# One joint block for the quantised projection and the state space part, mask addition on VectorE, and seven idle products ahead of two sets of transposes

### What does this kernel compute?

```python
# 2: quantised projection
w_fp8, w_scale = _quant_e4m3(weight)
x_fp8, x_scale = _quant_e4m3(x2d)
out = ((x_fp8 @ w_fp8.T) * (x_scale * w_scale)).astype(bfloat16)

# 3: state space part; h = 32 heads, n = 128 states, hd = 8
ssm_params = x @ Wx
B_ssm, C_ssm, delta_bias = ssm_params[..., :n], ssm_params[..., n:2*n], ssm_params[..., 2*n:]
gate = sigmoid(x @ Wg + bg)
delta = softplus(delta_bias[..., :, None] + B_ssm[..., None, :])
hst = exp(d_t * A) * hst + d_t * d_t          # scan over 1024 tokens
y = einsum('blhn,bln->blh', hs, C_ssm)
y_full = (y[..., None] + xg * Dp[None, None, :, None]).reshape(b, l, dm) * gate
return y_full @ Wo

# 4: causal attention (16 heads of 16) with rmsnorm, whose row maxima are taken first, then a gated MLP
scores = where(causal, q @ k.T / sqrt(HD), min); probs = softmax(scores)
```

### What was edited?

The two blocks become one: no barrier between them, one set of buffers (many of the projection's are laid into parts of x and of the state space buffers), and the logits of the first heads are issued right after the projection of the second chunk. B is kept in f32 and added by one f32 product per chunk in place of three bf16 ones. The gate's products and tanh move behind the logits of the last heads, and its affine step is folded into the last products (hence the factors 0.5). ScalarE, not VectorE, scales the quantiser's input. Seven f32 products that nobody reads are issued before `turn(0)` in the joint block and in `phase_qkv_second`. In the last attention VectorE adds the mask while it reduces (`tensor_tensor_reduce`, one per head).

```diff
+    NZ, NU, RQ = 3, 5, 2
+    SKIP_AT, GATES_IN, WARM_UP = 17, (2, 0), 7
...
+                def step_inputs(n):
+                    project(n, psD, 2 * N, 2 * N + SH, left, dl_ok)
+                    project(n, psB, 0, N, b_kept, b_ok)
...
+                def logits(q):
+                    z = psZ[q % NZ]
...
+                    if q >= NZ:
+                        pe.wait_ge(d_ok, q - NZ + 1)
...
+                    for ch in range(CPB):
+                        if q == 0:
+                            pe.wait_ge(b_kept, ch + 1)
+                        pe.matmul(z[:, ch, :], c.ident[:, :], B32[:, chunk(ch)], start=True, stop=False)
+                        if q == 0:
+                            pe.wait_ge(dp_ok, ch + 1)
+                        last = pe.matmul(z[:, ch, :], chosen, dp[:, chunk(ch)], start=False, stop=True)
+                    last.then_inc(z_ok, 1)
...
+                pe.wait_ge(o16_ok, CPB)
+                pe.wait_ge(x_ok, 1)
+                for _ in range(WARM_UP):
+                    pe.matmul(psO[:, 0, :], c.ident[:, :], wg[:, :, :].rearrange("p k n -> p (k n)"), start=True, stop=True)
                 turn(0)
-                projections(0)
+                step_inputs(0)
+                read_out_rows(0)
                 turn(1)
-                gates(0)
-                projections(1)
-                gates(1)
+                step_inputs(1)
+                pe.wait_ge(const_ok, 4)
+                logits(0)
+                logits(1)
+                read_out_rows(1)
+                logits(2)
+                logits(3)
+                for q in range(SH):
+                    if q + 4 < SH:
+                        logits(q + 4)
+                    if q % 2 == 0 and q > 0:
+                        read(q - 1)
+                    if q >= SH - 2:
+                        gates(q - (SH - 2))
+                read(SH - 1)
...
+                act.preload_act_table_set("exp_and_others")
+                act.wait_ge(bias_ok, 1)
+                for n in range(CPB):
+                    tanh(n)
...
+                    if q == SKIP_AT:
+                        add_skip(0)
...
                 gate(0)
-                split(1)
+                add_skip(1)
                 gate(1)
...
+                pe.wait_ge(x_ok, 1)
+                for _ in range(WARM_SECOND):
+                    pe.matmul(psQ[:, 0, :], c.ident[:, :], wq[:, :, :].rearrange("p k n -> p (k n)"), start=True, stop=True)
                 turn(0)
...
                     for h in range(heads):
                         last = pe.matmul(psM[t % 2][:, h * keys:(h + 1) * keys], Q[n][0:MR, h0 + h, s * P:(s + 1) * P],
-                                         K[n][0:MR, half, h0 + h, 0:keys], start=True, stop=not masked)
-                        if masked:
-                            last = pe.matmul(psM[t % 2][:, (h + 1) * keys - 2 * P:(h + 1) * keys], c.identb[:, :],
-                                             c.own_masks[:, 1, 2 * (s % 2):2 * (s % 2) + 2, :].rearrange("p m k -> p (m k)"), start=False, stop=True)
+                                         K[n][0:MR, half, h0 + h, 0:keys], start=True, stop=True)
...
+                        if diagonal:
+                            for h in range(heads):
+                                last = dve.tensor_tensor_reduce(masked[next(spares) % 6][:, 0:keys], psM[t % 2][:, h * keys:(h + 1) * keys], hidden[:, s % 2, CH - keys:CH],
+                                                                1.0, MASKED, ALU.add, ALU.max, mx[n % 2][:, half, h0 + h, s:s + 1])
```

More of the change, by code:

```diff
@@ L1 @@
+import itertools
 from contextlib import ExitStack
@@ L1516, in _, with phase_fp8_and_ssm, head_of @@
             dve.reciprocal(c.xscale[:, 1:2], c.xscale[:, 0:1])
-def phase_fp8_and_ssm_inputs(c, a, m):
+def phase_fp8_and_ssm(c, a):
     nc = c.nc
-    with ExitStack() as ctx:
-        oscale = sbuf(nc, ctx, "p4_oscale", [P, 1])
[L1525 to L1529, removed]
+    NZ, NU, RQ = 3, 5, 2
+    SKIP_AT, GATES_IN, WARM_UP = 17, (2, 0), 7
+    HALF = TPC * D // 2
+    def head_of(q):
+        return (q // 16) * 16 + 4 * (q % 4) + (q // 4) % 4
+    with ExitStack() as ctx:
+        wx, wg, bg = c.wx, c.wg, c.bg
+        B32 = sbuf(nc, ctx, "p4_B32", [P, S])
+        CT = sbuf(nc, ctx, "p4_CT", [P, S])
+        dp = sbuf(nc, ctx, "p4_dp", [3 * SH, S], BF16)
+        dm = sbuf(nc, ctx, "p4_dm", [SH, CH], BF16)
+        u = [sbuf(nc, ctx, f"p4_u{i}", [P, S]) for i in range(NU)]
+        st = [sbuf(nc, ctx, f"p4_st{i}", [P, S]) for i in range(NU)]
+        sq = [sbuf(nc, ctx, f"p4_sq{i}", [P, S]) for i in range(RQ)]
+        AT = sbuf(nc, ctx, "p4_AT", [P, SH])
+        skip = sbuf(nc, ctx, "p4_skip", [P, 2, KD])
+        pick = sbuf(nc, ctx, "p4_pick", [3 * SH, 2, SH])
+        sel = sbuf(nc, ctx, "p4_sel", [3 * SH, SH], BF16)
+        ones = sbuf(nc, ctx, "p4_ones", [P, 4, 4 * SHD])
+        oscale = sbuf(nc, ctx, "p4_oscale", [P, 1])
         sums = sbuf(nc, ctx, "p4_sums", [P, 2 * CPB, TPC, 6])
@@ L1537, in phase_fp8_and_ssm_inputs @@
         half = sbuf(nc, ctx, "p4_half", [P, TPC])
[L1538 to L1546, removed]
[L1547 to L1548 removed]
+        quant = weight_quantiser(c, ctx, "p4_")
+        spare = [c.x[:, TPB * D + i * S:TPB * D + (i + 1) * S] for i in range((BATCH - OWN) * TPB * D // S)]
+        v, bits, normed = spare[0:2], spare[2], spare[3:5]
+        q8 = [spare[5][:, n * HALF:(n + 1) * HALF].bitcast(BF16) for n in range(CPB)]
+        o16 = [u[3][:, n * HALF:(n + 1) * HALF].bitcast(BF16) for n in range(CPB)]
+        c16 = [u[4][:, n * HALF:(n + 1) * HALF].bitcast(BF16) for n in range(CPB)]
+        n16 = [st[4][:, n * HALF:(n + 1) * HALF].bitcast(BF16) for n in range(CPB)]
+        qT = st[3][:, 0:HALF].bitcast(BF16).rearrange("p (k t) -> p k t", k=KD)
+        dres = [st[2][0:SH, n * CH:(n + 1) * CH] for n in range(CPB)]
+        psT, psQB, psO, psCD = (psum(nc, ctx, f"p4_ps{n}", [P, CPB, CH]) for n in ("T", "QB", "O", "CD"))
+        psQ = psQB[:, 0, :].bitcast(BF16).rearrange("p (k t) -> p k t", k=KD)
+        psB, psC, psD = psQB[:, 1, :], psCD[:, 0, :], psCD[0:SH, 1, :]
+        psZ, psY = (psT, psQB, psCD), psO
+        w_in, const_ok = c.sem("p4_w_in"), c.sem("p4_const_ok")
+        w8_ok, bias_ok, v_ok, step_ok, q8_ok, q_turned, qT_ok, out_ok, o16_ok = (c.sem("p4_" + n) for n in ("w8_ok", "bias_ok", "v_ok", "step_ok", "q8_ok", "q_turned", "qT_ok", "out_ok", "o16_ok"))
         summed, stats_ok, rstd_ok, added = (c.sem("p4_" + n) for n in ("summed", "stats_ok", "rstd_ok", "added"))
@@ L1560, in xT, with chunk, whole @@
         def xT(n, k):
-            return m["xT"][:, n * KD * CH + k * CH:n * KD * CH + (k + 1) * CH]
+            return c.attn[:, n * KD * CH + k * CH:n * KD * CH + (k + 1) * CH]
+        def chunk(n):
+            return slice(n * CH, (n + 1) * CH)
+        def whole(z):
+            return z[:, :, :].rearrange("p c t -> p (c t)")
         with nc.Block() as block:
@@ L1625, in project @@
                     for k in range(KD):
-                        last = pe.matmul(ps[:, :], wx[:, k, lo:hi], xT(n, k), start=k == 0, stop=k == KD - 1)
+                        last = pe.matmul(ps, wx[:, k, lo:hi], xT(n, k), start=k == 0, stop=k == KD - 1)
                     last.then_inc(ok, 1)
[L1629 to L1632, removed]
+                def step_inputs(n):
+                    project(n, psD, 2 * N, 2 * N + SH, left, dl_ok)
+                    project(n, psB, 0, N, b_kept, b_ok)
@@ L1633, in projections, with read_out_rows @@
+                def read_out_rows(n):
                     project(n, psC, N, 2 * N, c_kept, c_ok)
                 def gates(n):
[L1637 to L1640, removed]
+                    pe.wait_ge(d_ok, SH - 2 + n)
                     for f in range(KD):
                         for k in range(KD):
-                            last = pe.matmul(psO[:, f, :], wg[:, k, f * P:(f + 1) * P], xT(n, k), start=k == 0, stop=k == KD - 1)
+                            last = pe.matmul(psZ[GATES_IN[n]][:, f, :], wg[:, k, f * P:(f + 1) * P], xT(n, k), start=k == 0, stop=k == KD - 1)
@@ new lines, in read @@
+                def read(q):
+                    r = (q // 4) % 4
+                    if q % 16 == 1 and q > 1:
+                        pe.wait_ge(y_taken, q // 16)
+                    pe.wait_ge(prod_ok, q + 1)
+                    for ch in range(CPB):
+                        for p in (q - 1, q):
+                            j = p % 4
+                            last = pe.matmul(psY[32 * j:32 * j + 32, ch, :], ones[:, r, :], st[p % NU][:, chunk(ch)],
+                                             start=r == 0, stop=r == 3)
+                    last.then_inc(read_ok, 2)
@@ L1680, in keep_projections, with keep_inputs @@
-                def keep_projections(n):
-                    cols = slice(n * CH, (n + 1) * CH)
+                    act.activation(c.attn[:, n * KD * CH:(n + 1) * KD * CH], whole(psT), ACT.Copy).then_inc(xT_ok, 1)
```

(122 more changed lines are left out.)

211 lines of the change are left out of this document (35 added, 176 removed).

### What did one profiled run look like?

One profiled execution on the slowest core, in us unless ns is written; L12 is line 12 of the kernel. 1 busy time (PEld: TensorE's weight loads), 2 busy tenths in 40 slices (PEclk: granted clock), 3 DMA queues, 4 the chain that ended last, 5 costly groups with the idle time before them and its releaser, 6 DMA issues. The chain is left out here.

```text
span 870.2 us, 11854 instructions; the slowest of 8 cores (864.6 to 870.2 us)
## 1 busy us (share of the span) xinstructions
PE 710.6 (82%) x4227; PEld 259.2 (30%) x4227; DVE 562.0 (65%) x1149; ACT 525.6 (60%) x577; POOL 93.1 (11%) x144
## 2 busy tenths in 40 slices
PE   2699899999999999995258676766448889999897
PEld 1232233322333232221123222212043423443335
DVE  4246448776776676677773999999856285760123
ACT  0197789888998899882214998879303404445210
POOL 1600001010100110121110000000023450000001
PEclk9789899999999999998559899899578958999889
DMA  5421511111111111000510000000001690000000
GB/s 139 78 59 50 159 59 52 54 57 42 58 39 49 47 54 43 1 1 1 165 45 2 0 1 0 1 0 2 0 5 55 180 195 2 2 2 2 1 0 24
DMA packets 43320, 37.49 MB, mean 43 GB/s; under 512 B 15112, under 2 KB 41096, under 8 KB 43236
## 3 DMA queue, kind: packets, MB, share of 16 engines
q1 hardware_dynamic: 40836, 34.20, 14.0%
q10 hardware_dynamic: 1648, 1.64, 0.7%
q0 software_dynamic: 768, 0.79, 0.4%
HBM read 19.13 MB, written 4.51 MB: 27 GB/s over the span
## 5 line engine op out<-in xcount | busy, mean ns | idle before, releaser
L1295 ACT ACTIVATE b_E<-b_psS,itau 128x1024 f32<-128x1024 f32 (+1 forms) x320 | 304.6, 1042 | 36.3 <-PE b_psS L1196 29.0
L1196 PE MATMUL b_psS<-b_Q,b_K 98*128 98x512 f16 (+3 forms) x768 | 170.3, 337 | 13.8 <-issue 5.9
L1218 PE MATMUL b_psO<-b_E,b_vx 128*9 128x512 f32 (+3 forms) x1536 | 161.9, 496 | 0.4 <-DVE b_E L1355 0.2
L1196 PEld LDWEIGHTS b_psS<-b_Q,b_K 98*128 98x128 f16 x768 | 58.5, 99 | 165.4 <-ACT b_E L1295 81.6
L1355 DVE TENSOR_TENSOR b_E<-b_E,visible 128x256 f32<-128x256 f32 (+1 forms) x160 | 78.8, 526 | 35.7 <-ACT b_E L1295 35.2
L1858 PE MATMUL p_psZ<-Bp,ident_bf 128*128 128x512 bf16 x192 | 61.7, 436 | 40.7 <-DVE p_u L1949 36.7
L2548 ACT ACTIVATE ao_E<-ao_psS 128x1024 f32<-128x1024 f32 (+2 forms) x48 | 42.3, 883 | 66.5 <-PE ao_psS L2484 66.5
L1969 DVE TENSOR_TENSOR_SCAN p_st<-p_st,p_sq 128x1024 f32<-128x1024 f32 x32 | 73.1, 2284 | 1.2 <-ACT p_sq L1910 1.2
L2562 DVE TENSOR_REDUCE ao_mx<-ao_psM 128x1 f32<-128x512 f32 (+1 forms) x80 | 54.2, 690 | 24.0 <-PE ao_psM L2499 15.1
L168 POOL TENSOR_SCALAR b_rstd<-b_stats 128x4 f32<-128x4 f32 (+1 forms) x26 | 11.9, 457 | 355.0 <-DVE b_stats L161 355.0
L1872 PE MATMUL p_psY<-p_st,p_ones 128*32 128x512 f32 x128 | 36.7, 701 | 12.2 <-DVE p_st L1976 12.2
(11 more groups left out here) (271 smaller groups left out, 946.7 us busy)
## 6 DMA issues: line engine op xcount, KB each, us to landing
b_Q<-b_qp SPq DMA_DIRECT2D x364, 32.0 KB
x<-in_x SPq DMA_DIRECT2D x3, 1024.0 KB, 6.8
b_K<-k SPq DMA_DIRECT2D x21, 128.0 KB
k<-p_k_parts SPq DMA_DIRECT2D x4, 384.0 KB, 3.0
x<-k SPq DMA_DIRECT2D x6, 192.0 KB
v<-p_vx ACTq DMA_DIRECT2D x2, 544.0 KB, 4.8
ao_V<-v SPq DMA_DIRECT2D x4, 272.0 KB, 5.4
x<-in_x SPq DMA_DIRECT2D x2, 512.0 KB, 5.5
```

The lines of the kernel that those rows point to most:

```text
L1196: last = pe.matmul(out[:, h, :], K[0:ROWS, b % 2, g, kt * P:(kt + 1) * P], Q[0:ROWS, qc, g * HG + h0 + h, q0:CH], start=True, stop=not diag)
L1218: last = pe.matmul(psO[s % 2][row:row + M, q0:CH], v, e[:, h, :], start=kt == 0, stop=kt == (qc + 1) * TPC - 1)
L1295: act.activation(view(E[t % E_RING], B_JOBS[t]), view(slot(("scores", t)), B_JOBS[t]), ACT.Exp, scale=c.itau[:, 2:3]).then_inc(e_ready, 1)
```

### How fast was the old version?

| | |
|---|---|
| median of 3 runs | 874.47 us |
| profiled execution, its own time | 872.1 us |
| span of the profiled core (slowest of 8) | 870.2 us |
| spans of the 8 cores | 864.6 to 870.2 us |
| busy PE, DVE, ACT, POOL | 710.6, 562.0, 525.6, 93.1 us |
| TensorE clock granted, mean of the span | 0.893 |

### What happened to the run time?

The kernel now needs 1.5% less time.

The changed kernel takes 861.18 us (median of 4 runs, 859.83 to 893.09) against 873.56 us before; the ratio is 0.9849, with a 95% interval of 0.9822 to 0.9876. It lies inside the range, and 0.3 us under the predicted 861.5 us. The ratio leaves out executions in which one die ran at a lower granted clock than the other; for the changed kernel that is the one of 893.09 us.

What follows compares the result with a forecast made beforehand. A PE, ACT and DVE chain was to bound the blocks' meeting, VectorE the state space loop, TensorE the last attention. Terms -9.5 + 1 + 4.5 - 2 - 1 - 6 = -13 us gave 861.5 us, range 853 to 870.

Steps and rivals of the forecast that it cites:

- The first logits: Where the two blocks meet: first head's logits ready near 466.5 instead of 476 us, 9.5 us less, no longer run cold.
- The first seven idle products: Warm-up before the first chunk's transposes in the joint block: only breaks even, delaying turn(0) by about what it saves.
- The loop: State space loop: the f32 identity product costs TensorE 0.4 us more a head; VectorE stays the limit; 1 us lost.
- The end of the loop: At the loop's end the gates' 16 passes (7 to 14 us) stand before the last read: about 4.5 us lost.
- The out projection: Out projection after the loop, cold before at 5.68 us: a warm clock gives back 2 us.
- The second seven idle products: Second warm-up, in `phase_qkv_second`: gives 1 us.
- The masks on VectorE: Last attention: 64 mask products vanish, about 0.11 us each at full clock; VectorE has slack for extra reductions; 6 us less.
- The forecast's other side, 882 us: Whole kernel: 882 us if warm-ups run cold, gates delay the last read 10 us and tensor_tensor_reduce costs twice a reduction.

### Why the prediction came out right, and which of its steps were off

The time, 861.18 us against 861.5 us forecast, came out right, and the main cause is the one that was named: where the two blocks met, the first logits waited for work that they did not need. In the joint block they start 40.3 us after the block's start instead of 51.5 us, and the whole block fell from 211.2 to 202.1 us. With the joint block alone, all else as before, it took 201.8 us. The 9.1 us are most of the 10.7 us that the stages add up to. The second cause, 4.3 us, is the last attention (112.3 to 108.0 us); what lies between the two cost 2.7 us.

That the time was met within 0.3 us is luck. The sum was -13 us, the medians give -12.4 us and the stages -10.7 us, and every one of the six terms was off by 1 to 3 us, in both directions. In a later series on chip 2, where pairs of cores ran at a lower granted clock in every execution (0.81 for 100 us and more in the profiled one), the same kernel took 874.59 us against 875.06 us. That is outside the forecast's range; it had no term for that level.

- **The first logits.** Forecast 9.5 us earlier, measured 11.2 us. Half of it is the gate's products: with them put back ahead of the logits these started 5.6 us later. Another part is what stood between the last gate product and the first logits before, the tanh, the affine step and the change of block: tanh starts at 468.61 us and the logits at 472.58 us in the profile of before, 4 us. The rest is 1.6 us. The second chunk's projection for C, 1.8 us, stood ahead of the logits before and stands behind the first two heads' now; no run moved it alone. The forecast took these logits to run cold before. The first three of their products took 0.97 us there, mostly at full clock, and the next three 1.49 us, at half clock.
- **The first seven idle products.** Forecast to break even, and they do: with them the first logits start after 40.3 us, without them after 40.5 us. They hold TensorE for 7.7 to 9.3 us (9.1 us on the slowest core) and delay the transposes behind them by 2.8 us in the mean. These and the first chunk's projections regain it at full clock (together 4.9 us, and 8.0 us without the seven products).
- **The loop.** Forecast 1 us longer for the f32 identity products, measured 1.2 us shorter. The term for TensorE should have been nothing: VectorE is the limit and hid the longer products (from 480 to 600 us TensorE is busy 98.2 us, before 82.8 us, and VectorE 120.0 us, before 118.7 us). And two of VectorE's multiplications by the gate, 0.69 us each, which stood in the middle of the loop, moved behind it: the longest step from one scan to the next fell from 7.1 to 5.8 us.
- **The end of the loop.** Forecast 4.5 us lost, measured 3.3 us. The gate's products do stand in front of the last read, TensorE's last sum over the states: it starts 4.3 us later after its scan product than before (mean of the eight cores). But they warm the clock for it, and the read takes 1.91 us where it took 3.62 us. VectorE's steps behind it take 0.7 us more, as those that left the loop are now among them.
- **The out projection.** The step that missed outright. A warm clock was to give back 2 us. Between the last read and the out projection TensorE waits 4.55 us (gate, skip and barrier), and the out projection began at half clock again: 5.93 us against 5.68 us on the slowest cores.
- **The second seven idle products.** Forecast to give 1 us; they gave nothing. They save 3.4 us up to the first chunk's keys, all of it given back. The second chunk's queries wait for rows that ScalarE copies only behind its split of the first chunk's queries, and that waits for VectorE, whose work did not move. TensorE, done sooner, idles 3.42 us before the second queries instead of 1.36 us, and these run mostly at half clock. On core 2, with the idle products, the two sets of queries take 3.70 and 6.64 us, without them 6.78 and 3.70 us. From the out projection to the attention it is 59.8 us in the kernel before and 59.5 us in the changed kernel without the second seven. With them it is 60.1 us with the masks put back on TensorE, and 59.0 us on the six cores at a clock of 1.00 in the kernel without the first seven, where both sets of queries ran at full clock. Even that is only 0.5 us less than without them. The changed kernel's own profile has 62.3 us: about 2 us of it lie where the granted clock was 0.80 to 0.84, around 670 us, which the forecast did not have. The kernel without the second seven took 856.91 us.
- **The masks on VectorE.** Forecast 6 us, measured 4.3 us; with the masks put back on TensorE the attention took 112.4 us. The term was mis-sized: all 64 products were priced at 0.11 us of full clock, but 24 of them lie in the first part, ahead of the first scores, where TensorE also waited for VectorE's reductions, and gave 1.6 us (25.5 to 23.9 us on the slowest cores, mostly at half clock). The other 40, by that price 4.4 us, gave 3.0 us (86.1 to 83.1 us). VectorE took its extra work, 34.0 + 5.3 + 21.8 us in place of 54.2 us, without becoming the limit.

The forecast's other side, 882 us, asked for two fully cold warm-ups, a last read 10 us late and a reduction at twice its cost. None came: the first seven took 7.7 to 9.3 us and the second seven 6.3 us on seven cores, the read was 4.3 us late, and 512 columns of add and maximum took 0.69 us, as the plain reduction does.

TensorE: Matmul & The Clock Gate (the Trainium skill, "Why this matters for your kernels") advises to leave TensorE no long idle gaps between bursts of products. The traces agree in part: behind gaps of 4.55 us and 3.42 us the next products began at half clock, behind 1.36 us they ran at full clock. Behind 3.33 us, the wait ahead of the second seven, they took 6.28 us on seven cores, nearly all at full clock, and 9.01 us on the eighth. So the length of the gap alone did not settle it. By that rule alone the second idle products look like a gain; the trace shows that the gap only moved to the next burst.

### What carries over to other kernels?

When two blocks are joined, ask what the first instruction of the second one really needs, and move the rest behind; here that was worth 9 us, but check what the moved work then delays, since it took back 3.3 us at the other end. Neither set of idle products that warm the clock paid here, one because it delayed what it sped up, the other because the work behind it soon waited for another engine: follow the clock and the waits through the next two bursts before counting such products. A term like "64 products at 0.11 us" needs a look at each stretch that they lie in: 24 of them gave 1.6 us where TensorE also waited for VectorE, and 40 gave 3.0 us where it was the limit. And a gain in TensorE's stages can be lost to the granted clock: measure on more than one chip.

### What did the runs show of the hardware?

- A granted clock between half and full, 0.81, with TensorE fully busy. In the first profile of the changed kernel all eight cores were granted 0.81 to 0.84 from 667 to 677 us. In the profile of it taken on chip 2 the stretches at 0.81 came to 100 us and more per core, on pairs of neighbouring cores. There core 0 was granted 1.00 and core 2 of the same die 0.81 from 740 to 760 us; the attention lasts 107.6 us on the one and 115.9 us on the other. The page TensorE: Matmul & The Clock Gate (the Trainium skill, "Seeing it yourself") describes a peak-current limit that takes a whole die to 13/16 once three of its cores run dense products. The level agrees (0.81); that it takes the whole die does not, as pairs of one die differed, nor that three busy cores bring it on. The eight cores of the kernel before were granted 1.00 (one of them 0.98) from 660 to 680 us, and 1.00 from 740 to 780 us, with TensorE busy at least 19.9 of 20 us from 740 to 760 us. On chip 2 all ten executions of the changed kernel had cores with a clearly lower mean clock, and 8 of 20 of the kernel before. Whether the denser TensorE work of the changed kernel calls it up was not tested and stays open.
- A tensor_tensor_reduce is two instructions in the trace, the operation and a read of the accumulator of 83 ns, and the pair costs little more than a reduction: with 512 columns 0.69 us for the first, as for the plain reduction, and the read lies almost wholly within it. The page VectorE: DVE Perf Modes (the Trainium skill, "Two Vector instructions with no wait between them") says that an operation that also writes out its accumulator is two instructions; the trace agrees, with 64 of each.
- Seven f32 products of 512 columns are 14 instructions in the trace. In one place they took 9.09 us from a half-clock start. In another, behind 3.33 us of idle, they took 6.28 us on seven cores and 9.01 us on one, in one and the same execution.
